# Two of the quantization products of the last stage made on GpSimd instead of VectorE

## What was changed

In the 13 turns that still have inputs to quantize, the input part of `y` and of `q` (128 x 256 each) is made on GpSimd. VectorE makes the hidden part (128 x 704), then waits for GpSimd: for `y` before it takes the exponent bits, for `q` at the start of the next turn. TensorE waits for both parts of `q`.

```diff
+        @block.gpsimd
+        def _(pool):
+            some = [P, NX, 16]
+            for i in range(ND - 3):
+                x = XN[:, 2 * i + 6:2 * i + 8].rearrange("p t (b s) -> p (t b) s", s=16)
+                pool.wait_ge(inv_ready, i + 1)
+                nc.gpsimd.tensor_tensor(y[:, 0:NX], x, bc(inv[:, 0:NX].unsqueeze(2), some), ALU.mult).then_inc(xy_ready, 1)
+                pool.wait_ge(grid_ready, i + 1)
+                wait(pool, x_turned, i + 1)
+                nc.gpsimd.tensor_tensor(q[:, 0:NX], grid[:, 0:NX], bc(scale[:, 0:NX].unsqueeze(2), some), ALU.mult).then_inc(xq_ready, 1)
...
-            def normalise(parts):
+            def normalise(parts, shared=0):
...
+                if shared:
+                    dve.sem_inc(inv_ready, 1)
+                    parts = parts[1:]
                 for src, b in parts:
                     own.mark(nc.vector.tensor_tensor(y[:, b], src, bc(inv[:, b].unsqueeze(2), [P, b.stop - b.start, 16]), ALU.mult))
                 own.wait()
+                if shared:
+                    dve.wait_ge(xy_ready, shared)
                 nc.vector.tensor_scalar(cst[:, at].bitcast(I32), y[:, at].bitcast(I32), 0x7F800000, None, ALU.bitwise_and
...
-            def round_off(k, at):
+            def round_off(k, at, shared=0):
...
+                if shared:
+                    dve.sem_inc(grid_ready, 1)
+                    at = slice(NX, NX + NH)
                 wait(dve, h_turned, k - 1)
                 nc.vector.tensor_tensor(q[:, at], grid[:, at], bc(scale[:, at].unsqueeze(2), [P, at.stop - at.start, 16]), ALU.mult
                                         ).then_inc(q_ready, 1)
...
                 dve.wait_ge(q_ready, i + 1)
+                shared = i + 1 if i + 3 < ND else 0
+                wait(dve, xq_ready, min(i, ND - 3))
...
                 pe.wait_ge(q_ready, i + 2)
                 if i + 3 < ND:
+                    pe.wait_ge(xq_ready, i + 1)
                     wait(pe, xqT_kept, i + 3)
```

More of the change, by code:

```diff
@@ L1564, in ffn2 @@
         stored = [sem(f"stored{p}") for p in range(2)]
+        inv_ready, xy_ready, grid_ready, xq_ready = (sem(n) for n in ("inv_ready", "xy_ready", "grid_ready", "xq_ready"))
         nc.all_engine_barrier()
@@ L1632, in _ @@
                     parts = [(inputs(2 * i + 6, 2), slice(0, NX))] + parts
-                at = normalise(parts)
+                at = normalise(parts, shared)
                 if i + 1 < ND:
                     hidden(i + 1)
-                round_off(i + 1, at)
+                round_off(i + 1, at, shared)
         @block.scalar
```

## The program it belongs to

```python
def fp4_quant_dequant(x):
    xb = x.reshape(shape[:-1] + (shape[-1] // BLOCK, BLOCK))      # BLOCK = 16
    scale = jnp.maximum(jnp.max(jnp.abs(xb), axis=-1, keepdims=True) / 6.0, 1e-12)
    xn = xb / scale
    idx = jnp.searchsorted(_MID, jnp.abs(xn))
    return (_GRID[idx] * jnp.sign(xn) * scale).reshape(shape)

def fp4_linear(x, w):
    return jnp.einsum('bsk,nk->bsn', fp4_quant_dequant(x), fp4_quant_dequant(w))

gate, y = fp4_linear(x, w_gate), fp4_linear(x, w_up)     # 128 -> 352
h = jax.nn.silu(gate) * y
return fp4_linear(h, w_down)                             # 352 -> 128
```

## Baseline

| What | Value |
| --- | --- |
| median of 3 runs | 919.0 us (917.83 to 919.29) |
| the profiled execution's own time | 919.23 us |
| its span | 917.5 us |
| VectorE busy, whole span | 770.6 us (84%) |
| GpSimd busy, whole span | 345.7 us (38%), none of it in the last twelve of 40 slices |

### One profiled run, no edit

The page is one execution under the profiler, slowest core; times in us unless marked ns, Lnnn a source line. Parts: engine busy times, 40 slices in busy tenths (PEclk is TensorE's granted clock), DMA queues, the critical chain, the costliest instruction groups (busy, mean ns, idle before and its releaser), DMA issues. The chain is left out here.

```text
span 917.5 us, 27821 instructions
## 1 busy us (share of the span) xinstructions
PE 749.6 (82%) x9152; PEld 610.3 (67%) x9153; DVE 770.6 (84%) x1368; ACT 536.4 (58%) x1605; POOL 345.7 (38%) x355
## 2 busy tenths in 40 slices
PE   3997899779879777998447999999999974766675
PEld 3876899779879777987324666666666542555454
DVE  6779999999999996774567998999997546999996
ACT  4265776576767656775144767777777632443442
POOL 4048888888883000021577775454000000000000
PEclk9998999989899998998758999999999997999998
DMA  8905687567667494663111121111000000000000
GB/s 304 396 31 157 190 249 222 159 177 217 207 185 223 142 255 119 192 180 101 41 53 50 52 52 41 26 41 35 4 3 4 2 3 0 13 17 13 18 11 24
DMA packets 90556, 96.52 MB, mean 105 GB/s; under 512 B 12658, under 2 KB 63538, under 8 KB 90418
## 3 DMA queue, kind: packets, MB, share of 16 engines
q1 hardware_dynamic: 62354, 41.77, 15.0%
q10 hardware_dynamic: 19872, 36.18, 13.6%
q0 software_dynamic: 8192, 16.79, 6.0%
HBM read 65.34 MB, written 29.36 MB: 103 GB/s over the span
## 5 line engine op out<-in xcount | busy, mean ns | idle before, releaser
L413 POOL DMA_INDIRECT slot_x<-X,slot x128 | 189.9, 1483 | 77.2 <-DVEq L884 38.3
L738 ACT ACTIVATE z_hid<-banks,z_b1T 128x128 f32<-128x128 f32 x576 | 165.3, 375 | 31.9 <-PE banks L584 18.4
L595 PE MATMUL banks<-z_w2T,z_hid 128*128 x1152 | 161.2, 285 | 13.4 <-ACT z_hid L738 12.3
L584 PE MATMUL banks<-z_xT,z_w1s 128*128 128x128 f32 x1152 | 161.9, 287 | 0.0
L595 PEld LDWEIGHTS banks<-z_w2T,z_hid 128*128 128x128 f32 x1152 | 147.7, 201 | 15.5 <-issue 15.3
L584 PEld LDWEIGHTS banks<-z_xT,z_w1s 128*128 128x128 f32 x1152 | 150.1, 204 | 0.0
L1141 POOL DMA_INDIRECT Q<-slot_y,slot x120 | 114.0, 950 | 39.8 <-issue 34.0
L1361 DVE TENSOR_REDUCE a_mx<-banks 128x4 f32<-128x512 f32 x128 | 79.4, 682 | 27.6 <-PE banks L1175 26.5
L1314 ACT ACTIVATE a_PT<-banks 128x512 f32<-128x512 f32 x128 | 66.1, 602 | 21.6 <-PE banks L1195 21.5
L572 PE MATMUL banks<-ident,z_xin 128*128 128x128 f32 x144 | 30.2, 294 | 36.2 <-ACT z_xT L723 23.5
L1306 ACT ACTIVATE a_ln<-a_mv,a_eps 128x33 f32<-128x33 f32 x36 | 11.6, 323 | 77.2 <-DVEq L1426 77.2
(11 more groups left out here) (274 smaller groups left out, 1643.8 us busy)
## 6 DMA issues: line engine op xcount, KB each, us to landing
z_w1s<-in_w1T ACTq DMA_DIRECT2D x138, 256.0 KB
slot_x<-z_yo SPq DMA_DIRECT2D x18, 512.0 KB, 8.4
z_xin<-slot_x SPq DMA_DIRECT2D x144, 64.0 KB
slot_y<-z_yo SPq DMA_DIRECT2D x144, 64.0 KB
z_w2T<-in_w2T SPq DMA_DIRECT2D x4, 1024.0 KB, 13.5
XN<-in_L_attn_x SPq DMA_DIRECT2D x4, 512.0 KB, 5.9
slot_x<-X,slot POOLq DMA_INDIRECT x128
X<-in_L_attn_x SPq DMA_DIRECT2D x4, 512.0 KB, 7.4
```

What stands on the lines that cost most here:

```text
L413: nc.gpsimd.indirect_dma_start(out=slot_x, out_offset=bass.IndirectOffsetOnAxis(ap=slot[:, t, k:k + 1].bitcast(U32), axis=0), in_=X[:, t], ...
L584: last = nc.tensor.matmul(PA[:, UP[j % len(UP)], f * P:(f + 1) * P], w1s[:, j % NWB, f * P:(f + 1) * P], xT[:, j // 2 % 3, (j % 2) * P:(j ...
L595: last = nc.tensor.matmul(PA[:, 3 + u % 2, (j % 2) * D:(j % 2 + 1) * D], hid[:, j % NHID, f * P:(f + 1) * P], w2T[:, bass.ds(e, 1), f * D: ...
L738: last = nc.scalar.activation(hid[:, j % NHID, f * P:(f + 1) * P], PA[:, UP[j % len(UP)], f * P:(f + 1) * P], ACT.Gelu, bias=b1T[:, bass.d ...
```

## Timing with the edit

Slower: a run takes 1.0% more time than it did.

The kernel with the change took 928.19 us (median of 4 runs, 926.91 to 928.30), against 918.46 us before (median of 4 runs, 917.83 to 919.29). The ratio is 1.0102 with a 95% interval of 1.0085 to 1.0120: slower by about 9.7 us.

What follows compares the result with a forecast made beforehand. The prediction took the last stage to be bound by VectorE's serial chain; y +0.44 and q +0.5 us, +0.94 us a turn, gave +12 us in 13 turns and 931 us. It predicted 930 us, range 914 to 936 us.

Steps and rivals of the forecast that it cites:

- one serial chain on VectorE: Last stage: bound by VectorE's serial chain, turns every 8.99 us, with both products that the change splits on it.
- The main cause: Products of y and q: VectorE and GpSimd mostly take turns, both reading two SBUF operands; chance of slower 0.64.
- not decisive: Trace before: the one overlap shown is short, GpSimd taking 0.50 us in it against a median of 0.47 us.
- the exclusion: Two-SBUF-input VectorE operation and SBUF-reading GpSimd operation exclude each other for the whole instruction; a partial exclusion would give less.
- The step that was mis-sized: Products in turns: y about 1.75 us, +0.44 us; q about 1.7 us, +0.5 us; +0.94 us a turn, +12 us in 13.
- Two of its terms: GpSimd's 256-column product estimated at 0.8 us; products in turns, GpSimd beginning about 80 ns after VectorE's signal, minus some overlap.
- A third term: Products of y before the change: taken to last 1.31 us.
- The way to the other side: Engines run side by side: each product saves 0.1 to 0.3 us, about 5 us to 914 us; chance of faster 0.25.

## Afterwards

### Why the prediction was right, and where its sum was off

**What bounds the stage.** The prediction read the last stage as one serial chain on VectorE, with both changed products on it. That held, but for one step of 1.10 us in each turn that the chain spends on ScalarE: what was added to a product or a hand-off, or taken off, came back in the turn. The 13 turns that the change touches went from 8.99 to 9.54 us.

**The main cause.** The forecast was that VectorE's and GpSimd's products, which both read two SBUF tensors, take turns instead of running side by side. This is shown. In the changed kernel GpSimd's 620 ns product starts 10 ns ahead, and VectorE's 128x704 product, issued beside it, takes 1357 ns instead of 885 to 892 ns. When VectorE did a reduction over the same 128x704 values instead, which reads one SBUF tensor, it stayed at 0.89 us beside the same GpSimd product. When GpSimd only filled a buffer for 631 ns, VectorE's products went back to 893 ns. When GpSimd's product read only values that VectorE wasn't using, they stayed at 1349 ns, so it is no matter of a buffer read in common. Nor is it one of a buffer written in common: in an earlier stage of the kernel before, a VectorE product of 128x256 that started 0.14 us into an addition of GpSimd's on other buffers took 0.67 instead of 0.42 us. The prediction had called the trace of the kernel before not decisive; this row in it already showed the wait. And with GpSimd's product made to start 0.13 us after VectorE's, it was GpSimd's that grew, from 0.62 to 1.24 us, while VectorE's took 0.89 us. The Trainium skill, page "SBUF — State Buffer", section "Who interferes with whom", states that a VectorE instruction with two SBUF inputs contends with a GpSimd instruction that reads SBUF and not with one that only writes it, and that the order of issue decides who blocks. These traces agree on each of the points, with the 1357 ns, 893 ns and 1.24 us just told. The prediction took the exclusion to hold for the whole instruction. It nearly does: from the first start to the last end the two took 1.37 us, whichever came first, against 1.51 us for 892 and 620 ns one after the other, so 0.14 us ran side by side. What these runs leave open is which operations of VectorE are free beside GpSimd, apart from the reduction.

**What a turn is made of.** Off VectorE came 0.61 us, where the prediction had 0.69 us: 0.34 us from y (the rows of the two products of y overlapped, and the second started only that long after the first, so not the whole 425 ns of the first could be saved) and 0.27 us from q (1158 to 892 ns). Added were 0.93 us of VectorE waiting inside its two products (2 times 0.465 us), and 0.23 us of hand-offs, which is what a turn gained when all products were put back on VectorE and only the signals and waits stayed. That sums to +0.55 us, the measured 9.54 - 8.99. In 13 turns it is +7.1 us.

**The step that was mis-sized.** The prediction put y at +0.44 us and q at +0.5 us a turn, +12 us in all. Both are too high: y cost +0.25 and q +0.31 us (from the end of the step before to the start of the step after). Two of its terms explain that. GpSimd's product of 256 columns was estimated at 0.8 us from the 471 ns of the one with 128 columns, and measured 0.62 us. And the prediction added the two products nearly end to end, with GpSimd starting 80 ns after the signal. GpSimd did start 80 ns after it (832.78 to 832.86 us), but VectorE's own product started only 90 ns after it (832.87 us), and so came second. Its row grew by 0.465 of GpSimd's 0.62 us. With VectorE's product made to go first a turn measured 9.68 us, +0.69 us, which is still below the +0.94 us forecast. A third term was off the other way: the prediction took the products of y to last 1.31 us before, the sum of the two rows, where the rows overlap and the two took 1.22 us.

**The total.** 930 us was forecast and 928.2 us measured. That they lie so close is partly luck: the turns gave +7.1 us and not +12 us, and the rest of the measured +9.7 us came from something that the prediction did not have. Of the 9.1 us between the two profiled spans 2.0 us lie outside the turns. Before the turns it is 0.6 us, in code that the change doesn't touch. Behind them it is 1.4 us: the granted clock of TensorE in the last 12 to 14 us is 0.63 of full speed after and 0.77 before. In the stretch of some 16 us ahead of that TensorE was busy for 10.2 us after and 10.0 us before, at 0.91 and 0.93. The last six products with the down weights, after and then before, show the difference:

```profile
921.85 1.49 PE L1755 MATMUL banks<-K,f_hqT 128*128 128x128 f32 x6
...
913.50 0.83 PE L1731 MATMUL banks<-K,f_hqT 128*128 128x128 f32 x6
```

The first ran at a granted clock of 0.50 (the low level, 1.2 GHz), the second at 1.00. The part behind the turns does not simply follow their length. It took 27.97 us before, 27.96 us with the hand-offs alone (0.78 granted at its end), 29.2 us with GpSimd only filling a buffer, where the turns were shorter than before (0.63), and 30.4 us with only y moved (0.50). These are single profiles, and why the clock differs stays open.

**The way to the other side.** Side by side, the engines would have saved 0.1 to 0.3 us on each product, the prediction said. The kernels in which nothing collided (VectorE doing reductions, or GpSimd filling a buffer) had turns of 8.60 and 8.62 us, 0.38 us under those before, so 0.19 us on each on average. That forecast was sized well, but its condition isn't met by these products.

### What to carry to other kernels

Before work goes from VectorE to GpSimd, look at what VectorE will be doing at that moment: beside a reduction a GpSimd product was free; beside a two-input product the two came one after the other. One input from SBUF is no guarantee: in an earlier stage of the kernel before, a TENSOR_SCALAR with one such input took 332 ns beside GpSimd's addition, where the median of its 32 is 203 ns (why was not tested):

```profile
L1367 DVE TENSOR_SCALAR a_mst<-a_mx x32: 201/203/332, 487.0 to 742.8; 128x16 bf16<-128x16 f32 x32
```

Its columns are minimum, median and maximum in ns. In a trace this shows as a longer row of the engine that came second, not as idle time, so compare the mean of a row with that of the same shape elsewhere. In a serial chain each extra signal costs too, here 0.11 us, so moving a product of 0.4 us has little to win even when nothing collides: 0.19 us here.

### What the runs showed of the hardware

- The engine that waits for the other shows the wait as its own busy time: 1357 ns against 892 ns on VectorE, 1236 ns against 620 ns on GpSimd.
- GpSimd's two-input operation grows by less than its size: 471 ns for 128 columns (the median of an addition), 620 ns for 256 (a multiplication; two points of different operations), and it costs the same with a broadcast operand (620 ns) as without (614 ns).
- A signal between two operations of VectorE that depend on each other costs 0.11 to 0.12 us of its chain, although the instruction itself is shown with 0.02 us.
